# Row transforms as three fp32r products of split pixels, and a 128-row first convolution

## The edit

The transposed pixels are no longer copied as one fp32 tile. ScalarE writes their fp32r high half, and VectorE then writes the fp32r low half (pixels less high half). The row table is split likewise at the start. The row transform becomes three fp32r products that add up in one bank. The low halves lie over S, GT and VS, so the first low half of a layer waits until the stores and loads that read VS are done. In the first layer the convolution's weights and the split pixels are 128 rows high; the rows from 16 on are zero, and XS is cleared once in a quarter.

```diff
+    with ExitStack() as under:
+        XT_halves = [under.enter_context(nc.sbuf_tensor(name, [128, 2, 4, 512], F32R)) for name in ("XT_high", "XT_low")]
+    XT = sb("XT", [128, 2, 4, 512])
+    S = sb("S", [128, 2, QIMG, 32])
+    GT = sb("GT", [128, 2, 512])
+    VS = sb("VS", [128, V_SLOTS, 512])
...
+    rows_r = ctx.enter_context(nc.sbuf_tensor("rows_r", [128, 2, 80], F32R))
...
-    conv0_w = ctx.enter_context(nc.sbuf_tensor("conv0_w", [16, 2, 128], F32R))
+    conv0_w = ctx.enter_context(nc.sbuf_tensor("conv0_w", [128, 2, 128], F32R))
...
 # TensorE, "conv"
                         if layer == 0:
-                            lhs, rhs = conv0_w[:, weight, :], rhs[0:16]
+                            lhs = conv0_w[:, weight, :]
...
 # TensorE, "rows"
-                    pe.matmul(r_banks[ROWS_AT[stage] % 2][0:80, :], rows_c[:, 0:80], XT[:, a % 2, b, :], start=True, stop=True) \
-                      .then_inc(rows_filled, 1)
+                    for k, (data, table) in enumerate(PRODUCTS):
+                        mm = pe.matmul(r_banks[ROWS_AT[stage] % 2][0:80, :], rows_r[:, table, :], XT_halves[data][:, a % 2, b, :],
+                                       start=(k == 0), stop=(k == 2))
+                    mm.then_inc(rows_filled, 1)
...
 # ScalarE
+                elif kind == "pix":
+                    act.wait_ge(p_filled, q * P_USES + P_AT[stage] + 1)
+                    act.activation(XT_halves[0][:, a % 2, :, 128 * b:128 * b + 128],
+                                   p_banks[P_AT[stage] % 2][:, :].rearrange("p (r n) -> p r n", r=4), ACT.Copy).then_inc(pix_high, 1)
...
 # VectorE
+                if kind == "coord_rows" and a == 0:
+                    dve.memset(XS[:, :, :, :].bitcast(F32), 0.0).then_inc(xs_cleared, 1)
...
                 elif kind == "pix":
-                    copy = dve.tensor_copy(XT[:, a % 2, :, 128 * b:128 * b + 128], bank[:, :].rearrange("p (r n) -> p r n", r=4))
+                    if a == 0 and b == 0:
+                        for slot in range(V_SLOTS):
+                            for left in (vs_out[slot], first_out[slot]):
+                                dve.wait_ge(left, (q * LAYERS + layer + 1) * (16 * MODES // V_SLOTS))
+                    dve.wait_ge(pix_high, (q * FORWARD + layer) * (UNITS * GROUPS) + GROUPS * a + b + 1)
+                    high, low = (half[:, a % 2, :, 128 * b:128 * b + 128] for half in XT_halves)
+                    copy = dve.tensor_tensor(low, bank[:, :].rearrange("p (r n) -> p r n", r=4), high, ALU.subtract)
```

More of the change, by code:

```diff
@@ L154, in sem @@
         return ctx.enter_context(nc.semaphore(name))
+    with ExitStack() as under:
[4 more added lines that the diff above has]
+    VS = sb("VS", [128, V_SLOTS, 512])
     X = sb("X", [128, GROUPS, 32, 2 * WIDTH])
     T = sb("T", [128, MODES, 512])
-    VS = sb("VS", [128, V_SLOTS, 512])
     UT = sb("UT", [80, 2, 4, 512])
     U = sb("U", [80, 4, 512])
-    XT = sb("XT", [128, 2, 4, 512])
+    rows_r = ctx.enter_context(nc.sbuf_tensor("rows_r", [128, 2, 80], F32R))
     W = sb("W", [128, PAIRS, KXM * CH])
     XP = sb("XP", [128, GROUPS, J, 128])
-    S = sb("S", [128, 2, QIMG, 32])
-    GT = sb("GT", [128, 2, 512])
     Y = sb("Y", [128, 2, 512])
@@ L192, in tower @@
     cleared, ident_made, split_weights = sem("cleared"), sem("ident_made"), sem("split_weights")
+    xs_cleared, pix_high = sem("xs_cleared"), sem("pix_high")
     conv0_filled, conv0_made = sem("conv0_filled"), sem("conv0_made")
@@ L299, in _ @@
         pe.wait_ge(ident_made, 2)
-        pe.wait_ge(cleared, 2)
+        pe.wait_ge(cleared, 3)
         pe.matmul(z_banks[0][0:16, 0:128], lift_t[:, :], conv_w[:, 0:128], start=True, stop=True).then_inc(conv0_filled, 1)
         pe.wait_ge(conv0_made, 2)
-        pe.wait_ge(split_weights, 2)
+        pe.wait_ge(split_weights, 4)
         with pe.Fori(0, QUARTERS) as q:
@@ L467, in _ @@
             dve.memset(bank[:, :], 0.0).then_inc(cleared, 1)
+        dve.memset(conv0_w[:, :, :].bitcast(F32), 0.0).then_inc(cleared, 1)
+        dve.wait_ge(cleared, 3)
         dve.wait_ge(consts_in, 16 * len(const_loads))
@@ L471, in _ @@
         dve.tensor_tensor(conv_r[:, 1, :], conv_w, conv_r[:, 0, :], ALU.subtract).then_inc(split_weights, 1)
+        dve.tensor_copy(rows_r[:, 0, :], rows_c[:, 0:80]).then_inc(split_weights, 1)
+        dve.wait_ge(split_weights, 3)
+        dve.tensor_tensor(rows_r[:, 1, :], rows_c[:, 0:80], rows_r[:, 0, :], ALU.subtract).then_inc(split_weights, 1)
         dve.wait_ge(conv0_filled, 1)
-        dve.tensor_copy(conv0_w[:, 0, :], z_banks[0][0:16, 0:128]).then_inc(conv0_made, 1)
+        dve.tensor_copy(conv0_w[0:16, 0, :], z_banks[0][0:16, 0:128]).then_inc(conv0_made, 1)
         dve.wait_ge(conv0_made, 1)
-        dve.tensor_tensor(conv0_w[:, 1, :], z_banks[0][0:16, 0:128], conv0_w[:, 0, :], ALU.subtract).then_inc(conv0_made, 1)
+        dve.tensor_tensor(conv0_w[0:16, 1, :], z_banks[0][0:16, 0:128], conv0_w[0:16, 0, :], ALU.subtract).then_inc(conv0_made, 1)
         with dve.Fori(0, QUARTERS) as q:
@@ L483, in _ @@
                     if layer == 0:
+                        dve.wait_ge(xs_cleared, q + 1)
                         dve.wait_ge(planes_in, (q + 1) * (16 * GROUPS))
```

## What the kernel has to compute

```python
def _spectral_conv(x, w):                                    # M1 = M2 = 20 modes are kept
    x_ft = jnp.fft.rfft2(x, norm='ortho')
    out = jnp.einsum('bixy,ioxy->boxy', x_ft[:, :, :M1, :M2], w.astype(x_ft.dtype))
    ...
    return jnp.fft.irfft2(out_ft, s=(H, W), norm='ortho')

x = coords @ fc0_w + fc0_b                                   # 3 channels to 32
x = jnp.transpose(x, (0, 3, 1, 2))
for sw, cw, cb in (...4 layers...):
    x1 = _spectral_conv(x, sw)
    x2 = jnp.einsum('bchw,oc->bohw', x, cw) + cb[None, :, None, None]
    x = _gelu(x1 + x2)
x = jnp.transpose(x, (0, 2, 3, 1))
x = _gelu(x @ fc1_w + fc1_b)
return (x @ fc2_w + fc2_b)[..., 0]
```

## Where the time went without the edit

| What | Before |
|---|---|
| median of the runs | 3249.94 us |
| the profiled execution: its own time, its span | 3248.41 us, 3246.4 us |
| mean granted TensorE clock of that execution | 0.891 |
| TensorE busy | 2750.5 us (85% of the span) |
| VectorE busy, ScalarE busy | 1466.3 us (45%), 1098.6 us (34%) |
| row transform on TensorE (L413), 768 records | 394.8 us |
| convolution of 128 rows (L390), 1152 records | 386.4 us |
| convolution of 16 rows (L390), 384 records | 139.4 us |
| VectorE copy of transposed pixels (L513), 384 | 264.5 us, mean 691 ns |
| ScalarE copy of U (L457), 384 | 228.3 us, mean 595 ns |
| VectorE subtraction for the split (L493), 512 | 352.8 us, mean 689 ns |

### Its profile

One profiled execution on the slowest core, in us unless ns is written; L12 is line 12 of the kernel. 1 busy time (PEld: TensorE's weight loads), 2 busy tenths in 40 slices (PEclk: granted clock), 3 DMA queues, 4 the chain that ended last, 5 costly groups with the idle time before them and its releaser, 6 DMA issues. The chain is left out here.

```text
span 3246.4 us, 69653 instructions
## 1 busy us (share of the span) xinstructions
PE 2750.5 (85%) x26194; PEld 1773.9 (55%) x26194; DVE 1466.3 (45%) x2754; ACT 1098.6 (34%) x1772; POOL 516.7 (16%) x855
## 2 busy tenths in 40 slices
PE   6989899889898998999898989998989476666667
PEld 4647465556465655555565556565645244444444
DVE  3435353234354432344444324444543256565656
ACT  1324243523242344233333433333335322222222
POOL 1121221111221221121222111122121100000000
PEclk8989899969899989898999887999999788888888
DMA  6444443443445333435353245353532100000000
GB/s 157 94 118 108 130 103 101 82 113 88 129 103 137 95 96 74 129 88 139 93 143 105 72 81 129 81 149 104 134 118 48 53 4 4 3 4 3 4 0 3
DMA packets 177077, 277.51 MB, mean 85 GB/s; under 512 B 84497, under 2 KB 106529, under 8 KB 167025
## 3 DMA queue, kind: packets, MB, share of 16 engines
q1 hardware_dynamic: 89328, 197.16, 23.8%
q0 software_dynamic: 87424, 75.99, 9.7%
HBM read 113.23 MB, written 85.98 MB: 61 GB/s over the span
## 5 line engine op out<-in xcount | busy, mean ns | idle before, releaser
L401 PEld LDWEIGHTS z_bank<-pix_t,UT 80*128 80x128 f32 x4096 | 573.6, 207 | 154.6 <-issue 120.8
L401 PE MATMUL z_bank<-pix_t,UT 80*128 80x128 f32 x4096 | 605.1, 295 | 60.3 <-DMA UT<-VS 60.3
L450 ACT ACTIVATE X<-z_bank,conv_b 128x512 f32<-128x512 f32 x512 | 351.9, 687 | 820.8 <-PE z_bank L401 820.8
L513 DVE COPY XT<-p_bank 128x512 f32<-128x512 f32 x384 | 264.5, 691 | 623.9 <-PE p_bank L408 623.9
L286 POOL DMA_DIRECT2D T<-U x384 | 246.9, 643 | 1082.9 <-ACT U L457 1035.6
L390 PE MATMUL z_bank<-XS,conv_r 128*128 128x512 f32 x1152 | 386.4, 445 | 16.8 <-ACT X L450 16.8
L413 PE MATMUL r_bank<-XT,rows_c 128*80 128x512 f32 x768 | 394.8, 602 | 1.9 <-DVE XT L513 1.9
L447 ACT ACTIVATE VS<-h_bank 128x512 f32<-128x512 f32 x320 | 175.3, 594 | 557.0 <-PE h_bank L381 550.0
L493 DVE TENSOR_TENSOR XS<-X,XS 128x512 fp32r<-128x512 f32 (+1 forms) x512 | 352.8, 689 | 17.6
L408 PEld LDWEIGHTS p_bank<-ident,X 128*128 128x128 f32 x1536 | 201.3, 147 | 188.7 <-issue 188.7
L491 DVE CAST XS<-X 128x512 fp32r<-128x512 f32 (+1 forms) x512 | 214.7, 419 | 174.4 <-PE z_bank L390 173.9
(11 more groups left out here) (178 smaller groups left out, 2330.9 us busy)
## 6 DMA issues: line engine op xcount, KB each, us to landing
vd<-VS SPq DMA_DIRECT2D x320, 256.0 KB, 2.7
UT<-vd SPq DMA_DIRECT2D x112, 640.0 KB
T<-U POOLq DMA_DIRECT2D x384, 160.0 KB, 4.7
W<-in_spec_w SPq DMA_DIRECT2D x128, 200.0 KB, 10.0
UT<-VS POOLq DMA_DIRECT2D x320, 32.0 KB, 3.2
XP<-in_x_pix SPq DMA_DIRECT2D x4, 1024.0 KB, 10.4
X<-in_x_planes SPq DMA_DIRECT2D x16, 256.0 KB, 9.5
tok<-Y POOLq DMA_DIRECT2D x128, 8.0 KB, 1.9
```

What stands on the lines that cost most here:

```text
L401: mm = pe.matmul(zb[:, 128 * r:128 * r + 128], UT[:, a % 2, r, 128 * b:128 * b + 128], pix_t[:, :], start=False, stop=(r == 3))
L450: act.activation(X[:, b, 4 * a:4 * a + 4, :], z_banks[Z_AT[stage] % 2][:, :].rearrange("p (r w) -> p r w", r=4), ACT.Gelu, bias=conv_b[:, ...
L513: copy = dve.tensor_copy(XT[:, a % 2, :, 128 * b:128 * b + 128], bank[:, :].rearrange("p (r n) -> p r n", r=4))
```

## Measured

New time over old: 0.9713, so faster.

The kernel takes 3155.06 us after the change (4 runs, 3153.26 to 3159.29), against 3247.21 us before on the same chip (4 runs, 3239.38 to 3261.39): ratio 0.9713, with a 95% interval of 0.9677 to 0.9749. The profiled execution took 3153.26 us, its span is 3151.2 us; the mean granted clock rose from 0.891 to 0.907.

What follows compares the result with a forecast made beforehand. TensorE was taken to set the pace in the pixel loop, its steps back to back. The sum 3250 - 51 (step) - 40 (clock) - 8 (rows) = 3151 gave 3150 us, between 3095 and 3205 in 8 of 10 cases.

Steps and rivals of the forecast that it cites:

- both mechanisms in the first layer: First layer's pixel loop: 128-row convolution shortens the step, 51 us in all, and brings the clock back earlier, 40 us.
- the first layer's step falls from 3.29 us to the second layer's 2.89: First layer's pixel loop: 128 convolution rows save 0.40 us x 32 steps x 4 quarters = 51 us.
- The taller convolution brings the clock back early: First layer's loop: clock returns as early as in the second layer's, about 10 us saved per quarter, 40 in all.
- the time at half clock to be halved: First layer's loop: some 20 us at half clock become 10 in each quarter.
- Three fp32r products save 0.08 us a step: Row transforms on TensorE: 0.94 us for 1.02, some 0.08 us x 384 = 31 us saved.
- the longer chain through ScalarE and VectorE gives most of it back: Pixel copy, now two in a row: expected to return most of the 31 us, leaving 8 us.
- The way to slower that the prediction named: Longer chain sets the step, 0.3 us x 384 = 115 us, clock stays low: 3314 us; chance of slower 0.04.

## Review

### Why the prediction held, and which of its terms were off

The change took the kernel from 3247 to 3155 us. **The main cause is the first layer's convolution at 128 rows in place of 16**: done alone, it took the kernel from 3248.4 to 3189.6 us and the first layer's pixel loop, over four quarters, from 436.4 to 363.8 us. The split row transforms alone brought 28.3 us. The prediction (3150 us, between 3095 and 3205) had both mechanisms in the first layer; that its sum came within 5 us is luck in part, because errors in its terms cancelled: 18 us too much in the first layer, 20 too little for the rows, 7 for the rest of the span left out.

- *With 128 rows the first layer's step falls from 3.29 us to the second layer's 2.89, 51 us in all.* The step is right; the loop gained 42 us by it, measured with 80 rows, where the clock still came back late. Most of the difference is a wait that the sum didn't have: in the shorter loop ScalarE's copy into U waits until U's last content is stored, its Gelu and the next convolution come late, and with 80 rows the steps made longer by this add up to 8 us (none with 16 rows):

```profile
759.73 0.59 ACT L458 ACTIVATE U<-r_bank 80x512 f32<-80x512 f32 x1 [3.79 <-DMA T<-U]
...
760.22 0.68 ACT L451 ACTIVATE X<-z_bank,conv_b 128x512 f32<-128x512 f32 x1
...
760.95 0.97 PE L391 MATMUL z_bank<-XS,conv_w 80*128 80x512 f32 x3 [1.55 <-ACT X L451]
```

  What decides the step is on which side of a bound between 64 and 80 rows the convolution's height lies: 64 rows cost the same 3.28 us as 16, 80 rows the same 2.89 as 128. That the loss comes from the change of height inside a step, and not from the flat product as such, is read from where it sits, not shown by a run. At 16 rows it sits at the convolution's entry (0.17 us) and behind it, on the way to and through the 80-row products (0.11 us twice); the 16-row products themselves take 0.96 us, the 128-row ones 0.94. Behind the convolution the trace of the kernel before shows the weight loads of the 80-row products starting together with the first product, at 99.58 us, not ahead of it:

```profile
98.68 0.97 PE L390 MATMUL z_bank<-XS,conv_w 16*128 16x512 f32 x3
...
99.58 0.97 PEld L401 LDWEIGHTS z_bank<-pix_t,UT 80*128 80x128 f32 x8 [0.37 <-issue]
99.58 1.16 PE L401 MATMUL z_bank<-pix_t,UT 80*128 80x128 f32 x8
```

  In the second layer, where all products are 80 or 128 rows high, the same loads start 0.23 us ahead of the products, under the convolution:

```profile
309.68 0.94 PE L390 MATMUL z_bank<-XS,conv_r 128*128 128x512 f32 x3
...
310.23 1.09 PEld L401 LDWEIGHTS z_bank<-pix_t,UT 80*128 80x128 f32 x8
310.46 1.05 PE L401 MATMUL z_bank<-pix_t,UT 80*128 80x128 f32 x8
```

  The Trainium skill, in "TensorEngine Tiling (Array Packing)", Tiling Modes, says that a change of tiling mode drains TensorE, and lists modes of 128, 64 and 32 rows. The runs agree with that: the step is 3.28 us with 16 and 64 rows and 2.89 with 80 and 128. That these products run in different modes no run shows.

- *The taller convolution brings the clock back early, 40 us.* The mechanism held, the size was 30 us. With 16, 64 or 80 rows the granted clock stayed at 0.50 (1.2 GHz), though TensorE was busy in whole windows of 8 us, until after the loop's first row transform, in all four quarters (at 90 to 93 us in the first); with 128 rows it was back at 1.00 (2.4 GHz) ahead of the first row transform in all four, in the first by 80 us. The sum took the time at half clock to be halved. But the loop's first steps, which have no row transform yet, took 4.13 us at half clock and 2.64 at full clock, with 128 rows, which is more than half: at full clock each convolution there waits 0.34 us for ScalarE's Gelu, which frees its bank:

```profile
78.45 0.98 PE L391 MATMUL z_bank<-XS,conv_w 128*128 128x512 f32 x3 [0.34 <-ACT X L451]
```

  Between 80 and 128 rows the step at full clock is the same, and the loop differs by 30.2 us; without the waits for U's stores (8 us with 80 rows, 6 with 128) it would be 28. The Trainium skill, in "TensorE: Matmul & The Clock Gate", Part 1: The HAM clock gate, tells that the gate is set by how busy TensorE has been. Here the trace's busy time doesn't tell the two cases apart: with 80 rows TensorE was busy for 8.00 of 8.00 us and the clock stayed low, with 128 rows it was busy for 7.59 us of 72 to 80 us and the clock rose. The measurement decides; the two kernels differ in the height of this convolution alone, and all its rows from 16 on are zeros.

- *Three fp32r products save 0.08 us a step, and the longer chain through ScalarE and VectorE gives most of it back; 8 us remain.* This term was mis-sized: with the split rows alone 28 us remained. The saving, read from durations, was too small; the distances from start to start show more. With VectorE's wait for the high half taken away, the step fell from 2.89 to 2.72 us, 0.17 us less, and the second and third layers' loops from 719.6 to 685.4 us. From the products' first start to the transposes it was 0.77 to 0.79 us for 0.87, and from `z` to the rows about 0.81 for 0.89. The chain is real, as the prediction had it: every second convolution waits for its split, steps alternate between about 2.73 and 2.91 us, and the two loops take 701.5 us, so in the loops 16 of 34 us are given back. Behind each loop the last row transforms wait longer for their low half too, 0.99 us in place of 0.16, 10 us in all over the twelve loops of three layers. So for these two layers about two thirds go back, and "most" was right; the saving was twice what was read. The wait behind the second layer's loop, before and after the change:

```profile
328.01 3.36 PE L413 MATMUL r_bank<-XT,rows_c 128*80 128x512 f32 x7 [0.16 <-DVE XT L513]
```

```profile
307.51 0.69 PE L419 MATMUL r_bank<-XT_high,rows_r 128*80 128x512 f32 x2 [1.00 <-DVE XT_low L540]
```

- *Not counted:* clearing XS, 1.76 us in each quarter on VectorE, delays the copies that TensorE waits for at the start of a quarter. That wait rose from 8.9 to 18.5 us in all; with the split rows alone, where XS is not cleared, it was 8.7. The span outside the pixel loops grew by 7.4 us, less than this wait and the one behind the loops together; what became shorter there is not attributed.

With the terms as measured in the profiled executions: 42 + 30 for the first layer's convolution, 28 for the rows (10 in the first layer's loop, 18 in the second's and third's), 2 in the last layer, less 7 in the rest, is 95 us, the difference of the two spans (3246.4 and 3151.2); the medians are 92 apart. The way to slower that the prediction named (0.3 us more in each step, and a clock that stays low) did not come about: the chain added some 0.18 us in every second step, less than the products saved, and the clock rose.

### What to carry to other kernels

A product of few rows is not cheap merely because it is flat: here, among products of 80 and 128 rows, the 16-row convolution lengthened the step by 0.39 us and left the clock low for longer. Where the operands have the room, try rows of zeros (here 59 us of 3248, clearing included), and look at both effects apart, since 80 rows were enough for the one and not for the other. When a loop gets shorter, look for the store or load that it now runs into. Size a pipelined product by the distance from start to start in the loop, and when a copy becomes a chain over two engines, follow it up to the product that needs its end.

### What the runs showed of the hardware that was not expected

- TensorE, busy for whole windows of 8 us, stayed at 0.50 of its clock at the start of the first layer's loop when the convolution had 16, 64 or 80 rows, and rose to 1.00 only after the first 128-row row transforms; with 128 rows, of which 112 are zeros in the data and the weights, it rose ahead of them.
- The loss by a flat product goes by a jump, not by a slope: loop steps of 3.28 us at 16 and 64 rows and of 2.89 us at 80 and 128.
- The three fp32r products also shortened what stands ahead of them: from the start of the `z` products to the rows it took about 0.81 us in place of 0.89. The rows' weight load starts 0.78 us after `z` in both (310.46 to 311.24 before, 295.57 to 296.35 after); the fp32 product starts 0.11 us behind it, the first fp32r product 0.03.
